# Three matrix buffers, six row buffers and earlier row requests in the expert slots

## What was changed

The matrices WU, WD and B2 get three buffers (`NW`) in place of two, so that their loads wait for the up and down products of three slots earlier. The rows get six buffers (`NX`) with a semaphore each. SyncE issues WU(j), WD(j), B2(j) and then the rows of slot j+1; the rows of slot 0 are asked for ahead of those of slot 1. The two result tiles of a slot (`PARTS` is 2) go through the same four result buffers, numbered in one row. `SLOT` stays at 256.

```diff
 SLOT = 256
+PARTS = SLOT // P
...
-    E, NR, NX, WIDTH = 8, 4, 5, HT_TILES * DIM + (0 if gated else HT_TILES)
+    E, NR, NW, NX, WIDTH = 8, 4, 3, 4 + 4 // PARTS, HT_TILES * DIM + (0 if gated else HT_TILES)
...
-        WU = sb("WU", [KP, 2, KC, mats * HID])
-        WD = sb("WD", [P, 2, WIDTH])
-        B2 = sb("B2", [1, 2, DIM])
+        WU = sb("WU", [KP, NW, KC, mats * HID])
+        WD = sb("WD", [P, NW, WIDTH])
+        B2 = sb("B2", [1, NW, DIM])
...
+        def pairs_until(n):
+            return len(tiles) * (n + 1) if n < shared else dense_pairs + pairs * (n - shared + 1)
+
+        def downs_until(n):
+            return TT * (n + 1) if n < shared else dense_downs + PARTS * (n - shared + 1)
...
+            def load_rows(j):
+                if j >= NX:
+                    sp.wait_ge(s["ys_ready"], PARTS * (j - NX + 1) + 4)
+                sp.dma_start(XG[:, j % NX, :, :], rows[j * SLOT:(j + 1) * SLOT, :].rearrange("(h p) w -> p h w", p=P)
+                             ).then_inc(s[f"x_in{j % NX}"], 16)
...
             for j in range(N_SLOTS):
                 n = shared + j
                 e = sp.value_load(slot_i[0:1, j:j + 1], min_val=0, max_val=E - 1)
-                if j < 2 and shared:
-                    sp.wait_ge(s["pair_in"], len(tiles) * (j + 1))
-                elif j >= 2:
-                    sp.wait_ge(s["pair_in"], dense_pairs + pairs * (j - 1))
-                sp.dma_start(WU[:, n % 2, :, :].rearrange("p k m -> p (k m)"),
+                if n >= NW:
+                    sp.wait_ge(s["pair_in"], pairs_until(n - NW))
+                sp.dma_start(WU[:, n % NW, :, :].rearrange("p k m -> p (k m)"),
                              w_up[bass.ds(e, 1), :, :].rearrange("a p n -> p (a n)")
-                             ).then_inc(s[f"up_in{n % 2}"], 16)
+                             ).then_inc(s[f"up_in{n % NW}"], 16)
+                if n >= NW:
+                    sp.wait_ge(s["down_out"], downs_until(n - NW))
+                sp.dma_start(WD[:, n % NW, :], w_down[bass.ds(e, 1), :, :].rearrange("a p n -> p (a n)")
+                             ).then_inc(s[f"down_in{n % NW}"], 16)
+                if not gated:
+                    sp.dma_start(B2[:, j % NW, :], b2[bass.ds(e, 1), :]).then_inc(s[f"b2_in{j % NW}"], 16)
                 if j == 0:
                     sp.wait_ge(own["scattered"], 16 * 2 * TT)
-                if j >= NX:
-                    sp.wait_ge(s["ys_ready"], 2 * (j - NX + 3))
-                sp.dma_start(XG[:, j % NX, :, :], rows[j * SLOT:(j + 1) * SLOT, :].rearrange("(h p) w -> p h w", p=P)
-                             ).then_inc(s[f"x_in{j % 3}"], 16)
-                if j < 2 and shared:
-                    sp.wait_ge(s["down_out"], TT * (j + 1))
-                elif j >= 2:
-                    sp.wait_ge(s["down_out"], dense_downs + 2 * (j - 1))
-                sp.dma_start(WD[:, n % 2, :], w_down[bass.ds(e, 1), :, :].rearrange("a p n -> p (a n)")
-                             ).then_inc(s[f"down_in{n % 2}"], 16)
-                if not gated:
-                    sp.dma_start(B2[:, j % 2, :], b2[bass.ds(e, 1), :]).then_inc(s[f"b2_in{j % 2}"], 16)
+                    load_rows(0)
+                if j + 1 < N_SLOTS:
+                    load_rows(j + 1)
```

More of the change, by code:

```diff
@@ L1271, in sparse_experts @@
         before, all_ones = sb("before", [P, P], BF16), sb("all_ones", [P, P], BF16)
-        limit, over = sb("limit", [P, E, 4]), sb("over", [P, E, 4])
+        limit, over = sb("limit", [P, E, TOK // SLOT]), sb("over", [P, E, TOK // SLOT])
         blocks, upto, base, unit = (sb(n, [P, E]) for n in ("blocks", "upto", "base", "unit"))
@@ L1277, in sparse_experts @@
         XR = [sb(f"XR{i}", [P, TT, ROW]) for i in range(2)]
-        WU = sb("WU", [KP, 2, KC, mats * HID])
-        WD = sb("WD", [P, 2, WIDTH])
-        B2 = sb("B2", [1, 2, DIM])
+        WU = sb("WU", [KP, NW, KC, mats * HID])
+        WD = sb("WD", [P, NW, WIDTH])
+        B2 = sb("B2", [1, NW, DIM])
         counts = sb("counts", [P, TT * E], I32)
-        XG = sb("XG", [P, NX, 2, ROW])
+        XG = sb("XG", [P, NX, PARTS, ROW])
         XF = sb("XF", [KP, 2, KC, SLOT])
         H = sb("H", [P, 2, HT_TILES, SLOT])
-        YS = sb("YS", [P, 2, 2, DIM])
+        YS = sb("YS", [P, 4, DIM])
         HS = sb("HS", [P, HT_TILES, TOK]) if shared else None
@@ L1302, in sparse_experts @@
             nc, "made numbered counted zero_acc step logits_in turned row_copied rows_ready exp_in exp_done selected ranked "
-            "placed slots_known tails up_in0 up_in1 down_in0 down_in1 b2_in0 b2_in1 x_in0 x_in1 x_in2 x_turned x_ready pair_in act_done "
-            "hidden_done down_out added ys_ready results_in joined"))
+            "placed slots_known tails up_in0 up_in1 up_in2 down_in0 down_in1 down_in2 b2_in0 b2_in1 b2_in2 x_turned x_ready pair_in act_done "
+            "hidden_done down_out added ys_ready results_in joined " + " ".join(f"x_in{i}" for i in range(NX))))
         block = ctx.enter_context(nc.Block())
@@ L1319, in _ @@
             pool.wait_ge(s["counted"], 1)
-            pool.iota(counts[:, 0:4 * E], pattern=[[0, E], [SLOT, 4]], base=0, channel_multiplier=0
+            pool.iota(counts[:, 0:E * (TOK // SLOT)], pattern=[[0, E], [SLOT, TOK // SLOT]], base=0, channel_multiplier=0
                       ).then_inc(s["numbered"], 1)
             pool.wait_ge(s["numbered"], 2)
-            pool.tensor_copy(limit[:, :, :].rearrange("p e b -> p (e b)"), counts[:, 0:4 * E]).then_inc(s["counted"], 1)
+            pool.tensor_copy(limit[:, :, :].rearrange("p e b -> p (e b)"),
+                             counts[:, 0:E * (TOK // SLOT)]).then_inc(s["counted"], 1)
             pool.wait_ge(s["counted"], 3)
@@ L1347, in _ @@
             for j in range(N_SLOTS):
-                for h in range(2):
-                    pool.wait_ge(s["ys_ready"], 2 * j + h + 1)
+                for h in range(PARTS):
+                    at_ = PARTS * j + h
+                    pool.wait_ge(s["ys_ready"], at_ + 1)
                     nc.gpsimd.indirect_dma_start(
                         results, bass.IndirectOffsetOnAxis(ap=XG[:, j % NX, h, DIM + 1:].bitcast(I32), axis=0),
-                        YS[:, j % 2, h, :], None).then_inc(own[f"stored{j % 2 * 2 + h}"], 16)
+                        YS[:, at_ % 4, :], None).then_inc(own[f"stored{at_ % 4}"], 16)
+        def pairs_until(n):
+            return len(tiles) * (n + 1) if n < shared else dense_pairs + pairs * (n - shared + 1)
+        def downs_until(n):
+            return TT * (n + 1) if n < shared else dense_downs + PARTS * (n - shared + 1)
         @block.sync
         def _(sp):
+            def load_rows(j):
[3 more added lines that the diff above has]
+                             ).then_inc(s[f"x_in{j % NX}"], 16)
             for n in range(shared):
-                sp.dma_start(WU[:, n % 2, :, :].rearrange("p k m -> p (k m)"), w_up[E + n]).then_inc(s[f"up_in{n % 2}"], 16)
-                sp.dma_start(WD[:, n % 2, :], w_down[E + n]).then_inc(s[f"down_in{n % 2}"], 16)
+                sp.dma_start(WU[:, n, :, :].rearrange("p k m -> p (k m)"), w_up[E + n]).then_inc(s[f"up_in{n}"], 16)
+                sp.dma_start(WD[:, n, :], w_down[E + n]).then_inc(s[f"down_in{n}"], 16)
             sp.wait_ge(s["slots_known"], 1)
@@ L1384, in _ @@
+                if j + 1 < N_SLOTS:
+                    load_rows(j + 1)
             for i in range(4):
-                sp.wait_ge(own[f"stored{i}"], 16 * ((N_SLOTS - i // 2 + 1) // 2))
+                sp.wait_ge(own[f"stored{i}"], 16 * ((PARTS * N_SLOTS - i + 3) // 4))
             for i in range(2):
@@ L1396, in dense_up @@
                     if i == 0:
-                        pe.wait_ge(s[f"up_in{n % 2}"], 16 * (n // 2 + 1))
+                        pe.wait_ge(s[f"up_in{n % NW}"], 16 * (n // NW + 1))
                     if at_ >= 2:
@@ L1401, in dense_up @@
                         for k in range(KC):
-                            ins = nc.tensor.matmul(R[(2 * at_ + a) % NR][:, :], WU[:, n % 2, k, a * HID + m * P:
+                            ins = nc.tensor.matmul(R[(2 * at_ + a) % NR][:, :], WU[:, n % NW, k, a * HID + m * P:
                                                    a * HID + (m + 1) * P], XN[:, k, cols],
@@ L1407, in dense_down @@
             def dense_down(n):
-                pe.wait_ge(s[f"down_in{n % 2}"], 16 * (n // 2 + 1))
+                pe.wait_ge(s[f"down_in{n % NW}"], 16 * (n // NW + 1))
                 for t in range(TT):
@@ L1415, in dense_down @@
                     for m in range(HT_TILES):
-                        ins = nc.tensor.matmul(D[t % 2][:, 0:DIM], HS[:, m, t * P:(t + 1) * P], wd[:, n % 2, m, :],
+                        ins = nc.tensor.matmul(D[t % 2][:, 0:DIM], HS[:, m, t * P:(t + 1) * P], wd[:, n % NW, m, :],
                                                start=(m == 0), stop=(m == HT_TILES - 1))
@@ L1452, in turn @@
             def turn(j):
```

(34 more changed lines are left out.)

## What the kernel has to compute

```python
# GELU mixture
top_logits, top_idx = jax.lax.top_k(xn @ gate_w, 2)
top_gates = jax.nn.softmax(top_logits, axis=-1)
gates = jnp.zeros((T, 8)).at[jnp.arange(T)[:, None], top_idx].set(top_gates)
h = jax.nn.gelu(jnp.einsum('td,edh->teh', xn, w1) + b1, approximate=False)
y = jnp.einsum('teh,ehd->ted', h, w2) + b2
out = jnp.einsum('ted,te->td', y, gates)
...
# SwiGLU mixture, per expert
h = jax.nn.silu(g) * u
return jnp.einsum('tei,ehi->teh', h, dw)
...
out = shared_all.sum(axis=1) / NS + jnp.einsum('teh,te->th', routed_all, combine)
```

## Baseline

| what | value |
| --- | --- |
| time, median of 3 runs | 5445.69 us (5443.51 to 5459.6) |
| the profiled execution: its time, its span | 5460.56 us, 5458.8 us |
| TensorE (PE) busy in the span | 4234.4 us, 78% |
| VectorE busy in the span | 3774.2 us, 69% |
| GELU slots, from 3440 to 3685 us: TensorE busy, granted clock, moved | 200.32 of 245 us, 0.83, 99 GB/s |
| SwiGLU slots, from 4820 to 5080 us: TensorE busy, granted clock, moved | 241.77 of 260 us, 1.00, 121 GB/s |

### Profiler output for the unedited kernel

How to read it: one execution, slowest core, us unless ns; L and a number is a source line. 1 busy time by engine, 2 the same in 40 slices (tenths; PEclk the granted TensorE clock), 3 DMA queues, 4 the chain that set the end, 5 groups by cost and what they waited for, 6 DMA issues and landing times. The chain is left out here.

```text
span 5458.8 us, 38512 instructions
## 1 busy us (share of the span) xinstructions
PE 4234.4 (78%) x11737; PEld 2076.5 (38%) x11737; DVE 3774.2 (69%) x2865; ACT 2539.4 (47%) x4349; POOL 2694.2 (49%) x1278
## 2 busy tenths in 40 slices
PE   2598988888888889898989888686985111699795
PEld 1133333333333333333333334562544000378452
DVE  0299999999999999999999735003314899422263
ACT  0476667676767676666667524112021222211242
POOL 4288788887888888888887700110000333111000
PEclk9899999999999999999999979787575555799896
DMA  2223232322323132313232200330010000135100
GB/s 52 85 83 131 87 117 98 115 109 94 115 98 136 69 135 77 138 71 133 83 131 81 96 9 1 97 96 17 0 53 9 0 0 0 36 89 143 38 1 9
DMA packets 94857, 399.92 MB, mean 73 GB/s; under 512 B 18259, under 2 KB 42980, under 8 KB 59164
## 3 DMA queue, kind: packets, MB, share of 16 engines
q1 hardware_dynamic: 85508, 381.15, 20.0%
q0 software_dynamic: 6464, 9.68, 0.6%
q10 hardware_dynamic: 2680, 6.62, 0.5%
HBM read 378.63 MB, written 18.77 MB: 73 GB/s over the span
## 5 line engine op out<-in xcount | busy, mean ns | idle before, releaser
L832 POOL TENSOR_TENSOR H<-H,CR 128x2048 f32<-128x2048 f32 x352 | 1591.9, 4530 | 352.1 <-DVE H L892 351.8
L892 DVE TENSOR_TENSOR_SCAN H<-DA,DB 128x2048 f32<-128x2048 f32 x384 | 1696.7, 4418 | 82.1 <-PE Y L715 74.0
L715 PE MATMUL Y<-H,ident 128*128 128x512 f32 x3072 | 1455.7, 625 | 100.7 <-POOL H L832 100.7
L767 ACT ACTIVATE DA<-DT,A 128x512 f32<-128x512 f32 x1536 | 974.6, 710 | 148.3 <-DVE H L892 147.1
L715 PEld LDWEIGHTS Y<-H,ident 128*128 128x128 f32 x3072 | 608.3, 202 | 945.0 <-issue 783.6
L879 DVE TENSOR_TENSOR DB<-DTUP,BR 128x2048 f32<-128x2048 f32 x384 | 882.2, 2298 | 83.6 <-ACT DTUP L775 62.2
L419 PE MATMUL R<-FO,WIN 96*128 96x512 f32 x792 | 371.4, 605 | 37.8 <-ACT G L467 32.8
L436 PE MATMUL R<-U,DG 128*128 128x508 f32 (+3 forms) x792 | 356.7, 593 | 8.1 <-ACT U L427 8.1
L2605 PE MATMUL T<-ident_b,PR 128*128 128x128 bf16 x192 | 29.0, 307 | 355.1 <-DVE PR L2738 355.1
L1475 PE MATMUL R<-XF,WU 96*128 96x256 f32 x1080 | 241.5, 383 | 3.2 <-ACT XF L1539 1.8
L419 PEld LDWEIGHTS R<-FO,WIN 96*128 96x128 f32 x792 | 149.6, 192 | 244.0 <-issue 176.7
(11 more groups left out here) (495 smaller groups left out, 6403.5 us busy)
## 6 DMA issues: line engine op xcount, KB each, us to landing
BR<-bc_rows SPq DMA_DIRECT2D x130, 1024.0 KB, 7.0
CR<-bc_rows SPq DMA_DIRECT2D x130, 1024.0 KB, 5.9
WU<-s_up SPq DMA_DIRECT2D x17, 1152.0 KB, 9.2
DG<-m_diag SPq DMA_DIRECT2D x17, 768.0 KB, 4.3
WIN<-m_in SPq DMA_DIRECT2D x17, 576.8 KB, 4.8
WD<-s_down SPq DMA_DIRECT2D x17, 576.0 KB, 4.0
WD<-a_w SPq DMA_DIRECT2D x15, 579.0 KB, 3.8
WU<-a_w SPq DMA_DIRECT2D x15, 576.0 KB, 5.5
```

The lines of the kernel that those rows point to most:

```text
L715: ins = nc.tensor.matmul(Y[:, :], c["ident"][:, :], H[:, v % RING, r, :], start=(n == 0), stop=(n == STATE - 1))
L767: nc.scalar.activation(DA[:, v % RING, r, :], DT[:, m, half[j % 2]], ACT.Exp, scale=A[:, t % 2, at:at + 1]).then_inc(s["da_ready"], 1)
L832: nc.gpsimd.tensor_tensor(H[:, v % RING, :, :], H[:, v % RING, :, :], CR[:, q, :, :], ALU.mult).then_inc(s["hc_done"], 1)
L892: nc.vector.tensor_tensor_scan(H[:, v % RING, :, :].rearrange("p r t -> p (r t)"), DA[:, v % RING, :, :].rearrange("p r t -> p (r t)"), DB ...
```

## Forecast, written ahead of the run

TensorE should set the slots' pace once rows arrive in time; 64.4 us from GELU and nearly all of 9.7 us from SwiGLU make 74 us, less 2 us: 5445.7 - 72 = 5373.7 us, predicted as 5374 us, range 5360 to 5395.

## Measured

The kernel now needs 1.5% less time.

The kernel now takes 5368.18 us (median of 4 runs, 5359.7 to 5374.49), against 5446.89 us for the kernel before (4 runs): 78.7 us less, a ratio of 0.985 with a 95% interval of 0.9829 to 0.9872.

What follows compares the result with a forecast made beforehand.

Steps and rivals of the forecast that it cites:

- The pace without a gap: GELU stage: twelve slots at 11.03 us each, TensorE's pace without a stop, in place of 16.40 us; 64.4 us saved.
- The gap is paid twice: GELU slots: TensorE's wait for rows costs itself plus slow matmuls, at a granted clock of 0.83 against 1.00.
- The queue keeps up: GELU slots: a slot's 1.35 MB of transfers takes 8.15 us, less than 11.03 us, so the lead remains.
- The rival: Shared DMA engines keep a slot's transfers at 16.4 us, so the time stays at 5446 us; chance of within 0.3%: 0.04.
- The mis-sized term: SwiGLU stage: nearly all of the 9.7 us in eleven waits for rows would come back.
- The 2 us set aside for waits left over: Both stages: 2 us taken off the 74 us of expected savings for waits that may be left.

## Looking back

### Why the prediction was right

The forecast was 72 us less, the measured difference 78.7 us. In the profiled executions the slots account for 78.2 us: 65.4 us in twelve GELU intervals, 11.9 us in twelve SwiGLU intervals and 0.9 us in the first up product of the GELU slots.

The main cause of the outcome: in each GELU slot TensorE stood for the slot's rows, because they were the last of a batch of transfers (WD, B2, WU, rows) asked for only when the down product that frees WD's buffer was done. In twelve intervals this cost 65.4 us, 33.6 us of standing and 31.7 us of slowed matmuls (a mean granted clock of 0.83 in place of 1.00, and of 0.51 in the first half of the down product behind one of the gaps). The change removes the wait by two means, and either would do; the prediction took them together. With the new order alone (two matrix buffers, six row buffers) the kernel took 5362.75 us; with three matrix buffers alone (rows asked for between WU and WD, five row buffers) 5377.68 us; the kernel before took 5442.5 us beside both.

- *The pace without a gap.* The prediction took one interval without a stop from the trace before, 11.03 us, for all twelve; they measured 10.96 us. That term, 64.4 us, came out at 65.4 us.
- *The gap is paid twice.* The prediction held that a gap costs its own length and then slow matmuls. Filling the gap with matmuls that nobody needs, with all waits and buffers as before, made the kernel 25.9 us faster, and the down product's first half behind it took 2.2 us in every slot. The Trainium skill (TensorE: Matmul & The Clock Gate, "HAM oscillation — how this bites in real kernels") describes this pattern, a wait for DMA in each tile after which the next matmuls run slow; the trace before agrees behind ten of its twelve gaps, with 4.20 us in one of them for a half product that takes 2.22 us without the gap.
- *The queue keeps up.* The forecast held that 8.15 us of transfers fit into 11.03 us. They do: at 139 GB/s no wait for rows is left in the GELU slots but the first one of 29.4 us, for the scatter. The rival, transfers that hold the old pace of 16.4 us, didn't come. (The profile's page has 194.0 KB for the rows that the prediction puts at 199 KB; its sum of 1.35 MB stands.)
- *The mis-sized term: the SwiGLU slots.* The forecast gave back the 9.7 us of waits there; twelve intervals went from 188.33 to 176.44 us, 11.9 us. An interval without a wait took 14.71 us already before, and one with a wait of 1.45 us took 16.35: each of the eleven waits cost about 0.2 us more than its own length, since the transposes no longer ran into the end of the up product (without a wait they start 10.37 us after it starts, and it takes 10.53 us). The 2 us set aside for waits left over weren't needed.
- The first up product of the GELU slots, behind the wait of 29 us, took 7.64 us in place of 8.56, at a mean granted clock of 0.70 in place of 0.62. Nothing in the change explains it, and in the other three traces it took 8.12 to 8.30 us.

Not tried were the sixth row buffer alone and the new order without it. In the trace before, SyncE's waits in the GELU slots name the down product in front of WD (174.6 us in 13 times) and none for a row buffer, which argues that the sixth alone would have moved nothing; whether the new order needs it stays open.

### What to carry to other kernels

When an engine waits each round for a small transfer, look at what is asked for ahead of it after the same wait: here 194 KB of rows stood behind 1,155 KB of matrices that TensorE needed later, and putting them ahead of half of that was worth the whole gain, without a third matrix buffer. Price a gap on TensorE by the busy time of the same instructions with and without it, not by the idle time alone; here that doubled it. Where a gap can't be closed, useless matmuls in it can be cheaper than leaving it open: here they saved 25.9 us.

### What the runs showed of the hardware

Whether the clock fell behind a gap did not follow from the gap's length alone. TensorE's timeline of the kernel before, three slots near the end of the GELU stage (the number in brackets is the gap):

```profile
3623.66 1.02 PE L1458 MATMUL T<-ident,XG 128*96 128x128 f32 x4 [2.28 <-DMA XG<-gelu_rows]
...
3625.55 4.21 PE L1494 MATMUL D<-WD,H 128*128 128x192 f32 x12
...
3630.62 3.88 PE L1494 MATMUL D<-WD,H 128*128 128x192 f32 x12
...
3642.13 0.64 PE L1458 MATMUL T<-ident,XG 128*96 128x128 f32 x4 [2.45 <-DMA XG<-gelu_rows]
...
3643.22 2.23 PE L1494 MATMUL D<-WD,H 128*128 128x192 f32 x12
...
3655.44 0.64 PE L1458 MATMUL T<-ident,XG 128*96 128x128 f32 x4 [2.14 <-DMA XG<-gelu_rows]
...
3656.53 2.22 PE L1494 MATMUL D<-WD,H 128*128 128x192 f32 x12
```

After a gap of 2.28 us both halves of the down product were slow (4.21 and 3.88 us), after gaps of 2.45 and 2.14 us neither was. The other nine waits for rows between the slots of that stage, 2.58 to 3.57 us, all had a slow first half behind them (3.90 to 4.21 us). In the slow halves the granted clock was 0.50 to 0.55, in the first halves behind the gaps of 2.45 and 2.14 us 1.00. The gaps of 0.16 to 1.62 us in the SwiGLU slots and those up to 0.99 us with the new order alone had no slow half behind them.
